# DLRM tower on one core: ten fields by one-hot lookup, gathers by field over whole blocks, last block by halves in float32, high parts of x and h1 by ScalarE

**Trace summary.** How to read it: one execution, slowest core, us unless ns; L and a number is a source line. 1 busy time by engine, 2 the same in 40 slices (tenths; PEclk the granted TensorE clock), 3 DMA queues, 4 the chain that set the end, 5 groups by cost and what they waited for, 6 DMA issues and landing times.

```text
span 405.3 us, 14215 instructions
## 1 busy us (share of the span) xinstructions
PE 321.7 (79%) x6049; PEld 297.7 (73%) x6049; DVE 220.4 (54%) x684; ACT 135.6 (33%) x265; POOL 276.2 (68%) x292
## 2 busy tenths in 40 slices
PE   0566669859999799895999599996999699968556
PEld 0456568748988689885988499885988589858456
DVE  1799558914595637734395526835395527702123
ACT  2254323224233524341433324341434324332202
POOL 5777777777777777777777777777777777771000
PEclk9999989998999989996999979996999889996958
DMA  7966824682267115631257115641357115320320
GB/s 206 208 199 171 225 61 115 138 202 59 56 133 200 54 52 115 195 77 52 65 136 188 52 52 113 192 89 52 64 146 177 52 52 117 108 55 21 52 57 1
DMA packets 41518, 44.15 MB, mean 109 GB/s; under 512 B 29268, under 2 KB 34396, under 8 KB 40494
## 3 DMA queue, kind: packets, MB, share of 16 engines
q1 hardware_dynamic: 32278, 24.91, 25.8%
q0 software_dynamic: 9216, 18.89, 17.4%
HBM read 38.12 MB, written 5.65 MB: 108 GB/s over the span
## 4 chain that ended last, share of the span: by engine, by line
POOL 49%; issue 18%; PE 16%; DVE 7%; DMA 5%; SPq 2%; ACT 1%; POOLq 0%; ACTq 0%; DVEq 0%
POOL rows L259 49%; PE ps_o L286 5%; DVE onehot L619 4%; PE ps_g L311 3%; PE ps_m L325 3%; DMA h<-small_tables 3%; DVE tbl_lo L610 2%; DMA rows<-tables,idx 2%; SPq L213 2%; PE ps_t L297 2%; PE ps_o L369 1%; DMA x<-interaction_scratch 1%; PE ps_m L352 1%; PE ps_t L369 1%; PE ps_g L382 1%
## 5 line engine op out<-in xcount | busy, mean ns | idle before, releaser
L259 POOL DMA_INDIRECT rows<-tables,idx x288 | 276.0, 958 | 90.2 <-issue 86.3
L619 DVE TENSOR_SCALAR onehot<-oh_ids,rownum 125x256 fp32r<-125x256 int32 x512 | 159.6, 384 | 103.6 <-PE ps_o L286 66.7
L286 PE MATMUL ps_o<-onehot,tbl_hi 125*128 125x256 f32 x512 | 139.8, 307 | 31.6 <-DMA ident<-identity 14.9
L286 PE MATMUL ps_o<-onehot,tbl_lo 125*128 125x256 f32 x512 | 134.1, 296 | 0.4 <-issue 0.4
L286 PEld LDWEIGHTS ps_o<-onehot,tbl_hi 125*128 125x128 f32 x512 | 104.9, 205 | 39.0 <-DMA ident<-identity 14.9
L286 PEld LDWEIGHTS ps_o<-onehot,tbl_lo 125*128 125x128 f32 x512 | 105.2, 205 | 0.6 <-issue 0.6
L486 ACT ACTIVATE emb<-ps_o 128x256 f32<-128x256 f32 x64 | 38.4, 717 | 84.4 <-PE ps_o L286 84.4
L297 PE MATMUL ps_t<-ident,rows 128*128 128x128 f32 x288 | 46.3, 292 | 23.3 <-DMA rows<-tables,idx 23.2
L311 PE MATMUL ps_g<-emb 128*32 128x27 f32 x4096 | 54.9, 198 | 12.2 <-issue 5.9
L495 ACT ACTIVATE emb<-ps_t 128x512 f32<-128x512 f32 (+1 forms) x80 | 50.9, 664 | 37.2 <-PE ps_t L297 36.7
L311 PEld LDWEIGHTS ps_g<-emb 128*32 128x32 f32 x4096 | 46.3, 112 | 23.1 <-issue 16.0
(11 more groups left out here) (53 smaller groups left out, 211.8 us busy)
## 6 DMA issues: line engine op xcount, KB each, us to landing
oh_ids<-onehot_ids SPq DMA_DIRECT2D x8, 896.0 KB
rows<-tables,idx POOLq DMA_INDIRECT x288
interaction_scratch<-inter SPq DMA_DIRECT2D x32, 91.0 KB
x<-interaction_scratch SPq DMA_DIRECT2D x24, 117.0 KB
interaction_scratch<-inter SPq DMA_DIRECT2D x32, 81.2 KB
x<-small_tables SPq DMA_DIRECT2D x4, 448.0 KB
h<-small_tables SPq DMA_DIRECT2D x4, 448.0 KB
dense<-dense_t SPq DMA_DIRECT2D x8, 128.0 KB
```

Source lines behind the costliest of these rows:

```text
L259: pool.indirect_dma_start(rows[h][:, k, :], None, tables[k], bass.IndirectOffsetOnAxis(ap=idx[:, NG * (2 * i + h) + k:NG * (2 * i + h) + k ...
L286: mm = pe.matmul(o, tbl[p][:, k, c, :], onehot[k % 2][:, c, :], start=(c + p == 0), stop=(c == TCHUNKS - 1 and p == 1))
L619: op = nc.vector.tensor_scalar(onehot[k % 2][:, c, :], oh_ids[:, k, :], rownum[:, c:c + 1], None, ALU.is_equal)
```

**Old kernel.**

| | us |
|---|---|
| median of the timed runs | 406.42 |
| span of the profiled execution | 405.3 |
| TensorE busy | 321.7 (79%) |
| GpSimd busy | 276.2 (68%) |
| VectorE busy | 220.4 (54%) |
| ScalarE busy | 135.6 (33%) |
| start of the last gather (0.94 us long) | 365.74 |
| start of the last Gram matmuls (0.65 us long) | 376.47 |

**Computes.**

```python
e = stack([tbl_0[ids[:, 0]], ..., tbl_25[ids[:, 25]]], axis=1)      # (2048, 26, 128)
combined = concatenate([dense[:, None, :], e], axis=1)              # (2048, 27, 128)
inter = einsum('bfd,bgd->bfg', combined, combined)[:, iu, ju]       # 351 pairs, f < g
h = concatenate([dense, inter, dense], axis=1)                      # (2048, 607)
h = maximum(h @ W_top1 + b_top1, 0)                                 # 512
h = maximum(h @ W_top2 + b_top2, 0)                                 # 256
y = h @ W_top3                                                      # 1
```

**Patch.** The two fields 21 and 22 join the one-hot lookups, so 16 fields are gathered. `emb` is one buffer for a whole block, and the gathered rows go through a ring of seven groups of four gathers (two fields of a whole block, or four fields of a half in the last block). One-hot matrices are made and used in half-fields through four buffers, from int16 ids. The loops are written out. ScalarE makes the high parts of all tables and weights, of x, and of h1 (a second Relu from PSUM). Table and weight loads use four staging buffers. Layers of the last block run in halves, in float32, with float32 weights loaded again into `emb`. The last block's second half is stored from two queues.

The core of the diff (most removed lines stand in the listing above and are left out):

```diff
-ONEHOT = [3, 7, 9, 10, 11, 13, 15, 17]
+ONEHOT = [3, 7, 9, 10, 11, 13, 15, 17, 21, 22]
...
             pool.wait_ge(idx_loaded, 16)
             for i in range(BLOCKS):
+                for g in range(GROUPS):
+                    G = GROUPS * i + g
+                    wait(pool, transposed, G - RING + 1)
+                    for k in range(4):
+                        if i < LAST:
+                            field = 2 * g + k // 2
+                        else:
+                            field = 4 * (g % (GROUPS // 2)) + k
+                        pool.indirect_dma_start(
+                            rows[:, G % RING, k, :], None, tables[field],
+                            bass.IndirectOffsetOnAxis(ap=idx[:, 4 * G + k:4 * G + k + 1], axis=0),
+                        ).then_inc(gathered[G % RING], 16)
...
+            def lookup(i, k):
+                u = k // 2
+                if i == 0:
+                    pe.wait_ge(stage_split, k + 1)
+                if k % 2 == 0:
+                    wait(pe, onehot_placed, UNITS * i + u - 1)
+                b = (UNITS * i + u) % 2
+                o = ps_o[b][:, BLOCK * (k % 2):BLOCK * (k % 2 + 1)]
+                for q in range(2):
+                    part = 2 * (NO * i + k) + q
+                    pe.wait_ge(onehot_ready, part + 1)
+                    for c in range(PCH):
                         for p in range(2):
+                            mm = pe.matmul(o, tbl[p][:, k, PCH * q + c, :], onehot[:, part % PARTS, c, :],
+                                           start=(q + c + p == 0), stop=(q == 1 and c == PCH - 1 and p == 1))
                     mm.then_inc(onehot_used, 1)
...
+            def transposes(i, g):
+                G = GROUPS * i + g
+                pe.wait_ge(gathered[G % RING], 64 * (G // RING + 1))
...
+            def grams(i, banks):
+                for q in banks:
+                    if q == 0:
+                        pe.wait_ge(rows_placed, GROUPS * i + (GROUPS if i < LAST else GROUPS // 2))
+                        pe.wait_ge(onehot_placed, UNITS * (i + 1))
+                        pe.wait_ge(dense_placed, i + 1)
+                    if i == LAST and q == 2:
+                        pe.wait_ge(rows_placed, GROUPS * BLOCKS)
+                    wait(pe, gram_copied, 2 * (BANKS * i + q - 1))
+                    for u in range(BANK_ROWS):
+                        for j in range(QUADS):
+                            a = (HALF * (q // 2) + QROWS * j + BANK_ROWS * (q % 2) + u) * FEATURES
+                            mm = pe.matmul(
+                                ps_g[q % 2][QROWS * j:QROWS * j + FEATURES, FEATURES * u:FEATURES * (u + 1)],
+                                emb[:, a:a + FEATURES], emb[:, a:a + FEATURES],
+                                start=True, stop=True, tile_position=(0, QROWS * j))
+                    mm.then_inc(gram_done, 1)
...
+            def last_layer1(h):
+                if h == 0:
+                    pe.wait_ge(onehot_placed, UNITS * BLOCKS)
+                    pe.wait_ge(w_last_ready, 1)
+                    pe.wait_ge(x_loaded[PAIR_CHUNKS], 16 * BLOCKS)
+                    for c in range(PAIR_CHUNKS):
+                        pe.wait_ge(last_x_loaded[0][c], 16)
+                    order = [(c, n) for n in range(K1) for c in XORDER]
+                else:
+                    pe.wait_ge(rows_placed, GROUPS * BLOCKS)
+                    pe.wait_ge(h2_ready, K2 * LAST)
+                    pe.wait_ge(y_copied, LAST)
+                    order = [(c, n) for c in XORDER for n in range(K1)]
+                for c, n in order:
+                    if h == 1 and n == 0 and c < PAIR_CHUNKS:
+                        pe.wait_ge(last_x_loaded[1][c], 16)
                     r = PAIR_ROWS if c < PAIR_CHUNKS else 128
+                    mm = pe.matmul(last_l1(h, n), w1_last[0:r, c, 128 * n:128 * (n + 1)],
+                                   x[0:r, c, HALF * h:HALF * (h + 1)],
+                                   start=(c == XORDER[0]), stop=(c == XORDER[-1]))
+                    if c == XORDER[-1]:
+                        mm.then_inc(last_l1_done, 1)
+            def last_layer2(h):
+                if h == 1:
+                    pe.wait_ge(y_row, 1)
+                order = [(c, n) for n in range(K2) for c in range(K1)] if h == 0 else [
+                    (c, n) for c in range(K1) for n in range(K2)]
+                for c, n in order:
+                    if n == 0:
+                        pe.wait_ge(last_h1_ready[c], h + 1)
+                    mm = pe.matmul(last_l2(h, n), w2_last[:, c, 128 * n:128 * (n + 1)],
+                                   h1[:, c, HALF * h:HALF * (h + 1)], start=(c == 0), stop=(c == K1 - 1))
+                    if c == K1 - 1:
+                        mm.then_inc(last_l2_done, 1)
+            def last_layer3(h):
+                if h == 0:
+                    pe.wait_ge(last_h2_ready[1], 1)
+                for c in range(K2):
+                    pe.wait_ge(last_h2_ready[c], h + 1)
+                    mm = pe.matmul(last_l3(h), w3s[:, c:c + 1], h2[:, c, HALF * h:HALF * (h + 1)],
+                                   start=(c == 0), stop=(c == K2 - 1))
+                mm.then_inc(last_l3_done, 1)
...
+            lookup(0, 8)
+            transposes(0, 7)
+            lookup(0, 9)
+            pe.wait_ge(grams_cleared, 2)
+            grams(0, range(BANKS))
+            pe.wait_ge(w3_biases_loaded, 16 * 3)
+            for i in range(1, LAST):
+                lookup(i, 0)
+                lookup(i, 1)
+                transposes(i, 0)
+                transposes(i, 1)
+                lookup(i, 2)
+                lookup(i, 3)
+                transposes(i, 2)
+                lookup(i, 4)
+                lookup(i, 5)
+                transposes(i, 3)
+                lookup(i, 6)
+                lookup(i, 7)
+                transposes(i, 4)
+                layer1(i - 1, range(K1))
+                transposes(i, 5)
+                lookup(i, 8)
+                lookup(i, 9)
+                transposes(i, 6)
+                layer2(i - 1)
+                transposes(i, 7)
                 layer3(i - 1)
+                grams(i, range(BANKS))
+            i = LAST
+            lookup(i, 0)
+            lookup(i, 1)
+            transposes(i, 0)
+            transposes(i, 1)
+            lookup(i, 2)
+            lookup(i, 3)
+            transposes(i, 2)
+            lookup(i, 4)
+            lookup(i, 5)
+            transposes(i, 3)
+            for k in range(6, NO):
+                lookup(i, k)
+            transposes(i, 4)
+            grams(i, (0, 1))
+            transposes(i, 5)
+            layer1(i - 1, range(K1))
+            transposes(i, 6)
+            layer2(i - 1)
+            transposes(i, 7)
+            layer3(i - 1)
+            grams(i, (2, 3))
+            last_layer1(0)
+            last_layer2(0)
+            last_layer3(0)
+            pe.wait_ge(y_copied, LAST)
+            pe.wait_ge(gram_copied, 2 * BANKS * BLOCKS)
+            pe.transpose(y_turn, ycol[:, :], ident[:, :]).then_inc(y_turned, 1)
+            last_layer1(1)
+            last_layer2(1)
+            last_layer3(1)
...
+            def split_x_hi(m):
+                wait(act, l1_done, K1 * m)
+                for c in XORDER:
+                    r = 128 if c == PAIR_CHUNKS else PAIR_ROWS
+                    act.wait_ge(x_loaded[c], 16 * (m + 1))
+                    nc.scalar.activation(xr[0][0:r, c, :], x[0:r, c, :], ACT.Copy).then_inc(x_hi, 1)
...
+                    nc.scalar.activation(h1r[0][:, n, :], o, ACT.Relu, bias=b1s[:, n:n + 1]
+                                         ).then_inc(h1_hi, 1)
+                    nc.scalar.activation(h1[:, n, :], o, ACT.Relu, bias=b1s[:, n:n + 1]
+                                         ).then_inc(h1_ready, 1)
...
+            split_hi(11)
+            place_onehot(0, 4)
+            split_hi(12)
+            split_hi(13)
+            copy_grams(0, range(BANKS))
+            act.wait_ge(w3_biases_loaded, 16 * 3)
+            for i in range(1, LAST):
                 place_onehot(i, 0)
...
+            act.wait_ge(gram_copied, 2 * BANKS * BLOCKS)
+            store_last(act, 1, 1, range(QUADS))
+            act.wait_ge(h1_split, K1 * LAST)
+            act.wait_ge(l3_done, LAST)
+            last_relu(0)
+            act.wait_ge(last_l3_done, 1)
+            nc.scalar.activation(ylast[:, 0:HALF], last_l3(0), ACT.Copy).then_inc(ylast_ready, 1)
+            last_relu(1)
...
+                    part = 2 * (NO * i + k) + q
+                    wait(dve, onehot_used, part - PARTS + 1)
+                    for c in range(PCH):
+                        op = nc.vector.tensor_scalar(onehot[:, part % PARTS, c, :], ids,
+                                                     rownum[0:TPART, PCH * q + c:PCH * q + c + 1], None,
+                                                     ALU.is_equal)
+                    op.then_inc(onehot_ready, 1)
...
```

(228 more changed lines are left out.)

469 lines of the change are left out of this document (179 added, 290 removed).

**Forecast.** The prediction took TensorE, in place of the gathers, to bound the kernel: block 0 to 64 us, six blocks of 42 us (252), last block 41, tail 25, sum 382. It predicted 383 us, 372 to 396 in 8 cases of 10.

**Outcome.** Change in run time: +5.9%.

The changed kernel takes 431.22 us (median of four runs, 429.60 to 431.48), the kernel before beside it 406.34 us: ratio 1.059, 95% interval 1.056 to 1.063. The profiled execution spans 427.8 us. The forecast was 383 us.

The account below looks back on a forecast made before the run.

Parts of the forecast that it names:

- Gathers fall to 40 us a block and stop binding: GpSimd's gathers: 256 instead of 288, 40 us a block instead of about 45, ending near 325 us without further waits.
- TensorE needs 38.9 us a block at full clock, and 3 us of waits and low clock make 42: Middle blocks on TensorE: lookups 19.2, transposes 2.9, Grams 7.3, layers 1 and 2 8.6, layer 3 0.9 us; 3 us added.
- The 35.6 us given for a block of the kernel before: TensorE's need in a middle block of the kernel before, set against 38.9 us in the changed kernel.
- One-hot 9, that of the last field looked up, stands behind the split of h1 and is the main wait: Middle blocks: TensorE waits mainly for one-hot 9, within the 3 us a block allowed for waits and lower clock.
- Block 0 ends near 64 us: Start: two more tables put the first one-hots' end near 49 us instead of 41.6; delayed Gram copies end block 0 near 64.
- The last block takes 41 us: Last block, after six blocks of 42 us lead to 316 us: 41 us, its Grams ending near 357 us.
- The tail takes 25 us instead of 28: After the last Grams: the trip through memory stays, but only half a block without splits follows, about 25 us instead of 28.
- The strongest way to the other side, 46 us a block and 410 us: Middle blocks: single embedding buffer's in-order chains and half clock after stalls cost TensorE 4 us more a block; no chance given.

**Why the prediction was wrong.**

The forecast was 383 us, faster; measured were 431.22 us, 5.9% slower. The main cause is that TensorE's instructions did not arrive as fast as it used them. The change puts the 512 Gram matmuls of a block in one row, in code that is written out, and between 62 and 364 us TensorE halts for 27.3 us there, 0.2 us in the kernel before. Each of these 18 halts ends 1.2 to 1.5 us after a packet of the instruction queue has landed. With the same instructions in another order, each bank of 128 Gram matmuls followed by lookups or transposes of the next block, the halts fell to 11.5 us and the time from 431.22 to 412.98 us. In the middle blocks the changed kernel took 50.1 us a block (first to sixth start of layer 3, 98.24 to 348.55 us), this order 47.2.

- *Gathers fall to 40 us a block and stop binding.* Right: the wait for gathered rows in the middle blocks went away, and GpSimd waits 45.2 us for TensorE instead, so the last gather ends at 373.2 us and not near 325.
- *TensorE needs 38.9 us a block at full clock, and 3 us of waits and low clock make 42.* This step failed: the block took 50.0. The waits on other engines came to 17.1 us in six blocks, 2.8 each, as the 3 us allowed. What was missing is first the halts in the Grams, 4.6 us a block, which the sum had priced at a single bank of the kernel before (1.82 us, four times) and so at no halt at all. Next are the lookups, 21.7 us instead of 19.2; 1.7 us of that falls on the first two behind the Grams (5.5 us on average instead of 3.8), which begin at the lower clock. The 3 us were meant to cover the clock too. The rest is pace, from start to start and without the halts: transposes 3.4 us instead of 2.9, Grams 7.7 instead of 7.3, the three layers 9.8 instead of 9.5. 38.9 + 2.8 + 4.6 + 2.5 + 0.5 + 0.4 + 0.3 = 50.0 us. Over six blocks the miss is 48 us, more than the whole 46 us between the forecast's sum of 382 and the span of 427.8. (The 35.6 us given for a block of the kernel before comes to 35.4 by the same pitches; nothing hangs on it.)
- *What the sum could have been warned by.* The kernel before halts in its own trace where its code is written out and two banks of Grams stand in one row, in its last block:

```profile
372.18 1.95 PE L311 MATMUL ps_g<-emb 128*32 128x27 f32 x204
376.47 0.65 PE L311 MATMUL ps_g<-emb 128*32 128x27 f32 x52 [2.35 <-issue]
```

- *One-hot 9, that of the last field looked up, stands behind the split of h1 and is the main wait.* Right as a mechanism, though the wait itself is 0.9 us a block, less than the 1.4 us for the low part of x ahead of layer 1. With one-hot 9 made first, the kernel with spread Grams gained 9 us (412.98 to 403.92), but the one with TensorE's middle blocks as a loop, where the halts stayed, only 2.4 us.
- *Block 0 ends near 64 us.* Near, at 61.4 us, but in part by luck. The first one-hots ended at 46.4 us and not near 49, and one halt of the Grams, 1.95 us, is a wait for ScalarE's copy as forecast; two more, 1.60 and 1.22 us, are waits for instructions that the forecast did not have.
- *The last block takes 41 us.* It took 48.6, from 361.3 to 409.9. It has a halt of 0.9 us at its first lookup, 4.8 us of halts in its Grams (2.33 and 2.44 us), 2.2 us of waits around the layers of the block before, and the lower clock at its start and again behind the first Grams (granted 0.51 from 389.5 to 393.0 us).
- *The tail takes 25 us instead of 28.* Too dear: 17.9 us. The trip through memory costs nothing there: the first half's three layers, left for behind the last Gram, fill the 9.5 us until the second half's layers start, and these run without a wait for x. 61.4 + 299.9 + 48.6 + 17.9 = 427.8 us.
- *The strongest way to the other side, 46 us a block and 410 us.* It named the half clock and in-order waits, but not the halts for instructions, and it was too small: the block took 50.

The Trainium skill, page "Runtime: NRT & Kernel Launch", section "Instruction fetch mechanics", says that instructions are streamed in 16 KiB blocks of 256 and that crossing a block is mostly hidden. The block size agrees with the trace (16 KB a packet, 128 matmuls with their weight loads between halts). "Mostly hidden" held for lookups, 0.12 us a matmul, and not for Gram matmuls, about 0.014 us each: there a packet lasts 1.7 us and the next comes after 3.5 to 3.7.

In its middle blocks the kernel before ran its Grams almost without halts for two reasons: its loop was not fetched again (no packet in the instruction queue between 120 and 313 us), and its banks stood apart. The second alone nearly suffices there. With its loop written out, 48 packets instead of 18, it took 407.17 us, 0.2% more, with 4.4 us of halts ahead of Grams. Making TensorE's middle blocks a loop in the changed kernel, with the Grams still in one row, brought 431.87 us against 435.75 for the same kernel with the loop written out. Every other iteration ran its Grams through in 8.2 to 8.3 us, but two of these three then halted 4.7 and 5.1 us at the loop's end, and the others halted three or four times inside. Why that loop is fetched anew and the shorter one of the kernel before is not, was not settled; a smaller body was not tried.

The kernel with spread Grams and early one-hot stands at 45.1 us a block, 6.2 above the 38.9 of the sum. In the five blocks between these starts its halts are 1.1 us a block and TensorE's waits for other engines 1.9; and its lookups take 21.8 us instead of 19.2, although the granted clock is 1.00 in nearly all of them. In some of its blocks eight lookup matmuls take 1.25 us instead of 0.96, which is about what VectorE needs for the four comparisons that they read (1.21 us). That VectorE's pace is the next bound is likely, but no run tried it.

**What to carry to other kernels.**

A sum of matmul pitches holds only while instructions arrive: where many tiny matmuls stand in one row, count instructions per microsecond as well, and take the pitch from written-out code if that is what will run. Idle time that no semaphore explains, ahead of every 128th matmul, is the sign to look for. Put long matmuls between banks of tiny ones; here that order alone gave 18 us of 431. When a change lifts one bound, look at what the engine that takes over does between its busy stretches: here its busy time grew by 23 us and its block from about 45 to 50 us although the gathers left it room.

**What the runs showed of the hardware.**

- Instructions for TensorE came at one 16 KB packet (about 128 matmuls with their weight loads) every 3.5 to 3.7 us while it was starved in the changed kernel, up to 4.1 us in others; Gram matmuls use one up in 1.7 us. A packet itself was under way for 0.9 to 1.4 us, and TensorE went on 1.2 to 1.5 us after it had landed.
- A loop of some 1510 matmuls and weight loads ran with no packet in the instruction queue between 120 and 313 us; one of some 1570 was fetched anew in every other iteration.
- With three halts of 1.3 to 2 us in the 12 us of the Grams, the granted clock was 0.82 over the Grams and 0.75 over the 5 us behind them, between the levels of 1.2 GHz (0.5) and 2.4 GHz (1.00), although TensorE was busy throughout those 5 us. 512 Grams that ran through in 8.31 us kept 1.00. With the Grams spread the clock stayed at 1.00 in the block shown, and at 0.97 over the span instead of 0.91.
- Ids in int16 instead of int32 did not make the one-hot comparison cheaper: 380 ns for 125x256 against 384 ns before.
- One copy of 128x512 into `emb` takes ScalarE 813 ns, one of 128x256 took 717 ns: ten fields cost less there (32.5 us) than eight did (38.4 us).
